# A pair's second norm written by two ScalarE activations with a scale and a bias per row, in place of two VectorE operations

## The diff under test

VectorE now makes only the bias, minus the mean times the reciprocal deviation, a value per row (`o.nb`). ScalarE waits for it and writes the second norm as scale times row plus bias, one activation per block, and counts `fin_xn2` itself. ScalarE's next instruction, the high part, and the stores of the rows still wait for `fin_xn2`.

```diff
@@ def first / second of ScalarE @@
             if s == 4:
+                act.wait_ge(fin_nb, q + 1)
+                for m in range(w):
+                    ins = a.activation(o.tok[:, m, 0:D], o.tok[:, m, D:2 * D], ACT.Identity, bias=o.nb[:, m:m + 1],
+                                       scale=o.rstd[:, m:m + 1])
+                ins.then_inc(fin_xn2, 1)
                 act.wait_ge(fin_xn2, q + 1)
                 a.activation(o.xn2_hl[:, 0, 0:w, :], o.tok[:, 0:w, 0:D], ACT.Copy, scale=HSCALE).then_inc(fin_xn2_hi, 1)
@@ def second of VectorE @@
                 step(v_.reciprocal(o.rstd[:, 0:w], o.sd2[:, 0:w]), q)
-                for m in range(w):
-                    ins = v_.tensor_scalar(o.tok[:, m, 0:D], o.tok[:, m, D:2 * D], o.mv[:, m, 0:1], o.rstd[:, m:m + 1],
-                                           ALU.subtract, ALU.mult)
-                ins.then_inc(fin_xn2, 1)
+                v_.scalar_tensor_tensor(o.nb[:, 0:w], o.mv[:, 0:w, 0], -1.0, o.rstd[:, 0:w], ALU.mult, ALU.mult
+                                        ).then_inc(fin_nb, 1)
```

More of the change, by code:

```diff
@@ L391, in build @@
     f_ss, f_nr, f_nc, f_rn, f_sd2, f_rstd = (small(2) for _ in range(6))
+    f_nb = small(2)
     f_bn = [small(6) for _ in range(2)]
@@ L473, in build @@
     fin_dve, fin_scaled = sem("fin_dve"), sem("fin_scaled")
-    fin_mix, fin_relu, fin_ss, fin_nr, fin_var, fin_sd2, fin_xn2, fin_xn2T, fin_xn2T_out, fin_xn2_hi, fin_xn2_lo = (
-        sem(n) for n in ("fin_mix", "fin_relu", "fin_ss", "fin_nr", "fin_var", "fin_sd2", "fin_xn2",
+    fin_mix, fin_relu, fin_ss, fin_nr, fin_var, fin_sd2, fin_nb, fin_xn2, fin_xn2T, fin_xn2T_out, fin_xn2_hi, fin_xn2_lo = (
+        sem(n) for n in ("fin_mix", "fin_relu", "fin_ss", "fin_nr", "fin_var", "fin_sd2", "fin_nb", "fin_xn2",
                          "fin_xn2T", "fin_xn2T_out", "fin_xn2_hi", "fin_xn2_lo"))
@@ L491, in build @@
     y_st = [sem(f"y_st{k}") for k in range(NY)]
-    Finish = namedtuple("Finish", "x xnT g relu mixed tok xn2_hl xn2T junk ss nr nc rn sd2 rstd bn mv mix_ps tp_ps")
+    Finish = namedtuple("Finish", "x xnT g relu mixed tok xn2_hl xn2T junk ss nr nc rn sd2 rstd nb bn mv mix_ps tp_ps")
     Route = namedtuple("Route", "log diff eq exp cum hot top first sum prb pos drop base place slot low_i high_i low_hot "
@@ L498, in build @@
     pair_fin = Finish(
-        x_t, xnT_t, g_s, relu_h, mixed, tok_t, xn2_hl, xn2T, sq_junk, f_ss, f_nr, f_nc, f_rn, f_sd2, f_rstd, f_bn,
+        x_t, xnT_t, g_s, relu_h, mixed, tok_t, xn2_hl, xn2T, sq_junk, f_ss, f_nr, f_nc, f_rn, f_sd2, f_rstd, f_nb, f_bn,
         f_mv, mix_ps, tp_ps)
@@ L516, in build @@
         one(D), halves(place_of(D)), one(D), one(D), one(D), one(TOKW), halves(reg_c[:, 0:D]),
-        halves(reg_c[:, D:2 * D]), [place_of(D)], *(place_of(1) for _ in range(6)), [place_of(6)], one(2),
+        halves(reg_c[:, D:2 * D]), [place_of(D)], *(place_of(1) for _ in range(7)), [place_of(6)], one(2),
         bank[3][:, 0:D].rearrange("p (m d) -> p m d", m=1), halves(bank[5][:, 0:D]))
```

## What the kernel has to compute

```python
def _layernorm(x, axis=-1, eps=1e-05):
    m = jnp.mean(x, axis=axis, keepdims=True)
    v = jnp.var(x, axis=axis, keepdims=True)
    return (x - m) / jnp.sqrt(v + eps)
...
xn = _layernorm(x, axis=-1)
x = x + _L0_gnn_ref(xn, L0_gnn_W, L0_gnn_b, src, dst) + _L0_mix_ref(xn[None], L0_mix_w_qkv, L0_mix_w_out, L0_mix_b_out)[0]
x = x + _L0_ffn_ref(_layernorm(x, axis=-1)[None], L0_ffn_gate_w, ...)[0]
```

## The kernel as it stood

| what | before |
|---|---|
| time, median of 3 (lowest to highest) | 1359.1 us (1356.52 to 1361.74) |
| the profiled execution: its time, its span | 1362.75 us, 1361.6 us |
| busy share of the span: TensorE, VectorE, ScalarE, GpSimd | 93%, 82%, 64%, 65% |
| the operation taken out, L2566 on VectorE | 49 times, median 412 ns |
| its first and last start | 397.9 us, 1027.9 us |
| idle time of ScalarE before L1448, ended by L2566 | 34.1 us in 24 waits |

### Profiler output for the unedited kernel

The page is one execution under the profiler, slowest core; times in us unless marked ns, Lnnn a source line. Parts: engine busy times, 40 slices in busy tenths (PEclk is TensorE's granted clock), DMA queues, the critical chain, the costliest instruction groups (busy, mean ns, idle before and its releaser), DMA issues. The chain is left out here.

```text
span 1361.6 us, 37421 instructions
## 1 busy us (share of the span) xinstructions
PE 1264.5 (93%) x13672; PEld 1062.3 (78%) x13674; DVE 1116.0 (82%) x2034; ACT 867.0 (64%) x2034; POOL 886.0 (65%) x686
## 2 busy tenths in 40 slices
PE   4899999976899999999999999999997989899996
PEld 3466666644789999998999988999883979889986
DVE  7999999988877887888888898888863786767776
ACT  4688888866546666666665666666653667574654
POOL 6557774144188888888888888872025587867574
PEclk9899999987989999999999999999999999999999
DMA  9211111005854355556445456532114443442220
GB/s 299 70 48 52 48 45 39 28 16 176 233 104 89 78 99 106 106 102 136 90 103 117 92 99 140 106 72 68 51 48 141 143 144 100 125 142 83 88 74 23
DMA packets 96024, 133.53 MB, mean 98 GB/s; under 512 B 15990, under 2 KB 72718, under 8 KB 95841
## 3 DMA queue, kind: packets, MB, share of 16 engines
q0 software_dynamic: 45536, 64.03, 23.6%
q1 hardware_dynamic: 50320, 67.33, 15.0%
HBM read 92.87 MB, written 47.45 MB: 103 GB/s over the span
## 5 line engine op out<-in xcount | busy, mean ns | idle before, releaser
L1801 PE MATMUL bank<-reg_b,reg_a 128*128 128x256 f16 x4214 | 567.2, 274 | 2.0 <-ACT reg_a L1377 1.9
L1377 ACT ACTIVATE reg_a<-bank 128x392 f16<-128x392 f32 x688 | 329.8, 497 | 225.3 <-PE bank L1793 217.1
L2109 DVE TENSOR_TENSOR reg_c<-iota_v,reg_c 128x2048 f16<-128x2048 f16 (+1 forms) x274 | 358.3, 1324 | 82.0 <-PE bank L1793 77.1
L1069 POOL DMA_INDIRECT reg_a<-h_rows,reg_w x204 | 381.9, 1872 | 62.2 <-issue 62.2
L1801 PEld LDWEIGHTS bank<-reg_b,reg_a 128*128 128x128 f16 x4214 | 378.0, 98 | 40.8 <-issue 2.6
L1793 PE MATMUL bank<-reg_a,reg_c 128*128 128x98 f16 x2752 | 231.1, 209 | 11.7 <-ACT reg_a L1377 4.3
L1793 PEld LDWEIGHTS bank<-reg_a,reg_c 128*128 128x128 f16 x2752 | 190.5, 99 | 27.2 <-issue 12.9
L2109 DVE TENSOR_TENSOR reg_a<-iota_h,reg_c 128x1568 f16<-128x1568 f16 x172 | 166.6, 969 | 0.0
L998 POOL DMA_INDIRECT slot_rows<-reg_c x46 | 62.3, 1354 | 97.3 <-PE bank L1801 79.1
L2065 PE MATMUL bank<-w_hi,hid_hi 128*128 128x256 f32 (+1 forms) x368 | 107.4, 292 | 11.1 <-DVE w_lo L2804 5.8
L2067 PE MATMUL bank<-w_hi,hid_lo 128*128 128x256 f32 (+1 forms) x368 | 104.8, 285 | 0.0
(11 more groups left out here) (408 smaller groups left out, 2412.0 us busy)
## 6 DMA issues: line engine op xcount, KB each, us to landing
reg_b<-in_L_ffn_w SPq DMA_DIRECT2D x16, 1024.0 KB, 6.4
h_rows<-reg_b POOLq DMA_DIRECT2D x14, 896.0 KB, 10.7
tok_rows<-reg_e SPq DMA_DIRECT2D x24, 512.0 KB
x_t<-in_x SPq DMA_DIRECT2D x24, 256.0 KB
xnT_t<-xnT_rows SPq DMA_DIRECT2D x24, 256.0 KB
out<-reg_e SPq DMA_DIRECT2D x24, 256.0 KB
reg_a<-h_rows,reg_w POOLq DMA_INDIRECT x216
xnT_rows<-xnT_t SPq DMA_DIRECT2D x13, 256.0 KB, 2.0
```

The costliest lines, as they stand in the source:

```text
L1069: ins = g.indirect_dma_start(out=acc[i % 2][m][k], out_offset=None, in_=h_rows, in_offset=at, compute_op=ALU.add)
L1377: return a.activation(AT[k].rearrange("p h (w t) -> p h w t", w=2)[:, :, :, s * GROUP:(s + 1) * GROUP], tile_ps[bk][:, 0:GROUP * 2 * NB].r ...
L1801: ins = t_.matmul(agg_ps[k][:, 0:D], AT[k][:, h, :], h_all[:, half, h, :], start=(first and h + half == 0), stop=(last and h == NB - 1 and ...
L2109: return v_.tensor_tensor(out.rearrange("p t (v u) -> p t v u", u=2), iota.rearrange("p (v u) -> p v u", u=2).unsqueeze(1).to_broadcast(sh ...
```

## Timing with the edit

The kernel needs nearly the same time, 0.32% more.

The changed kernel took 1366.63 us (median of 29 runs, 1361.55 to 1370.79). The kernel before, run beside it, took 1362.61 us (1356.52 to 1370.3, 29 runs). The ratio is 1.0032, 95% interval 1.0020 to 1.0044: 4.4 us slower, between 2.7 and 6.0 (the two medians alone differ by 4.0).

What follows compares the result with a forecast made beforehand. The prediction took TensorE to bound the main phase, busy 98.28 of 100 us. It summed 1359.1 + 3 (ScalarE's delay) - 1 (VectorE's earlier compares) + 0.2 (tail) to about 1361 us, range 1354 to 1367 us.

Steps and rivals of the forecast that it cites:

- No change that counts: Whole kernel: about 1361 us against 1359.1; chance of staying within 0.5% 0.78, slower by over 0.5% 0.14.
- TensorE bounds the main phase, so VectorE's saving is slack: Main phase: VectorE spared 0.7 us a pair, 16 us over 24 pairs, nearly all of it slack.
- The strongest way to the faster side: Main phase: VectorE's 0.7 us a pair comes through by half, giving 1351 us; chance of over 0.5% faster 0.08.
- VectorE's earlier compares give back about 1 us: Main phase: VectorE's earlier index compares return about 1 us of the cost of ScalarE's delay.
- A delay of ScalarE reaches TensorE: Main phase, behind the high part: later back-to-back evacuations cost TensorE 0.1 to 0.2 us a pair, 2 to 4 in all.
- The activation was priced at 0.42 us: ScalarE's two new 128 by 256 activations: 0.42 us each by the last block's activation, 0.84 us a pair.
- The 0.67 us less of waiting: ScalarE before the norm work: waits only for the small product, some 0.7 us less than its earlier 1.29 us.
- The tail: After the main phase, nothing hides the chain: VectorE's 0.41 us becomes 0.16 plus 0.42 us, 0.2 us more.

## Afterwards

### Why the prediction was right, and which of its sizes were off

| activations a pair in the main phase | ScalarE time a pair | stretch of pairs | TensorE busy, idle in it |
|---|---|---|---|
| none, norm left out | 0 | 617.8 us | 612.3, 5.5 us |
| one with scale and bias, VectorE does the other block | 0.60 us | 621.3 us | 613.9, 7.4 us |
| two plain copies | 0.72 us | 621.4 us | 614.4, 7.0 us |
| none, VectorE does both blocks (the kernel before), two traces | 0 | 621.9, 621.7 us | 614.2, 7.7 and 614.0, 7.7 us |
| two with scale and bias (the change), and the same with the tail as before | 1.09 us | 625.2, 625.4 us | 615.6, 9.6 and 615.8, 9.6 us |
| four with scale and bias | 2.08 us | 635.5 us | 618.9, 16.7 us |

The stretch of pairs runs from the first pair's square root to the last pair's. An evacuation is ScalarE's move of adjacency tiles out of PSUM, for which TensorE's next matmuls wait. ScalarE's time is what the activations take together on the engine.

**The main cause.** The change is 4.4 us slower (ratio 1.0032, 1.0020 to 1.0044) because it puts 1.09 us of ScalarE's time per pair ahead of evacuations, and in some pairs TensorE then stands waiting for these. The stretch of pairs grew by 3.3 us from trace to trace (3.5 by the means of two traces each, 621.8 and 625.3), TensorE's idle time in it by 1.9 us, and its busy time, for the same matmuls, by 1.4 us, because the clock was at the lower level in one more place. Doubling the activations added another 10.3 us to the stretch; making them plain, 408 ns each in place of 594, took it back to 621.4 us. So the added time of ScalarE is the cause, and not the new handoff or VectorE's earlier work, which were the same with plain copies.

**No change that counts: right.** The forecast was 1361 us against 1359.1, 2 us or 0.15% slower, with a range of 1354 to 1367. Measured were 1366.63 us against 1362.61 for the kernel before in as many runs. The difference of 4.4 us is twice the forecast one, and 2 us lies under its interval of 2.7 to 6.0. The time is in the range, near its upper end, partly because the kernel before is itself 3.5 us slower by this median than by its first three runs.

**TensorE bounds the main phase, so VectorE's saving is slack: right.** VectorE's busy time fell by 14.1 us, and its idle time before its compares rose from 82.0 to 93.9 us. The strongest way to the faster side, in which half of that saving comes through, did not happen with the change. The forecast that VectorE's earlier compares give back about 1 us held: TensorE's waits for VectorE in the stretch of pairs went from 2.6 to 1.4 us. With VectorE relieved and ScalarE not loaded, the stretch of pairs was 4.0 us shorter, so the slack was not worthless. How much of this is VectorE's relief and how much ScalarE's earlier start wasn't separated.

**A delay of ScalarE reaches TensorE: the right mechanism, in fewer pairs.** The forecast had 2 to 4 us for it, and about 1 us given back. In the stretch of pairs TensorE's waits for evacuations rose from 5.1 to 8.1 us, by 3.0, and with the waits for VectorE counted its idle time rose by 1.9, close to the net 2. That is in part luck, because two sizes behind it were wrong in opposite directions; and the clock, which the forecast put at nothing, came on top.

- The activation was priced at 0.42 us, from another activation of the same shape. It took 0.594 us, and the two together 1.09 in place of 0.84. The row taken as the price was of an activation with a constant scale; this one reads a scale and a bias per row. The trace of before had the right price: the first norm (L1225), written in this very form, has a median of 607 ns in 49 activations. Here is its row, in the view of that line:

```profile
L1225 ACT ACTIVATE xn_t<-reg_a,ln_nb,ln_rs x49: 585/607/612, 27.3 to 303.6; 128x256 f32 x40, 128x256 f32<-128x256 f32 x9
```

The Trainium skill, in "ScalarE: Activation LUTs", section "What ACT_TABLE_LOAD costs", gives 186 ns plus 0.833 ns per element with constants, and about 93 ns more for each per-partition pointer operand. For 256 elements with two such operands that is an estimate of 585 ns, and 399 ns without. The traces agree to 9 ns: 594 and 408 ns, a difference of 186 ns for two operands.

- For this reason the high part started 0.40 us later in the pair compared above, and not 0.15 to 0.2. The 0.67 us less of waiting was as forecast (34.1 to 18.0 us over 24 pairs).
- The forecast took the delay of one pair, the one at 609 us, and multiplied it by 24. That pair is not typical. Of the 23 steps from one pair's root to the next, 13 are as long as before to 0.02 us; there ScalarE catches up before TensorE has to stand. New waits of 0.39 to 0.47 us stand in four pairs, and two waits that were long already (1.64 and 1.79 us) became 2.15 and 2.14. Before these two, ScalarE also loads an activation table for the square root (1283 ns each, L1445).
- Behind the second of these waits 1.5 us went to the clock: the same matmuls took 4.77 us, at a granted clock of 0.50 for most of them, and 3.24 us before, at 1.00. The forecast had no term for the clock. Past the first 30 us of the stretch of pairs, the clock was at the lower level nowhere with the norm left out, at one place in each trace of the kernel before (819 and 818 us), with one block each (977 us) and with plain copies (984 us), and at two with the change (818 and 978 us), with and without its tail; with four activations it was at two, for twice as long at the second. It fell each time behind a wait of TensorE of 1.64 to 3.13 us, but not behind every wait of that kind: in the kernel before it stayed at 1.00 behind the one of 1.79 us. So one more low place goes with the change in these traces, and whether it does so in every execution isn't shown.
- In the range where it was tried, the cost in the stretch rose faster than the time added: two plain copies (0.72 us) cost 3.6 us over none, the two real ones (1.09 us) 7.5, four (2.08 us) 17.7.

**The tail: right in kind, half in size.** 0.2 us was forecast, from 0.42 us of activation. It took 0.60 us, and the tail grew by 0.4 us, from 12.9 to 13.3. With the tail alone put back the ratio stayed at 1.0036 (1.0019 to 1.0052), so this term is too small for the times to show.

**What stays open.** 3.5 and 0.4 us make 3.9 of the measured 4.4, which lies inside its interval of 2.7 to 6.0. The experts' stretch was 3.0 us longer in the trace of the changed kernel. Over six traces with the same experts' work it lay at 331.4 and 331.2 (before), 334.4 (the change), 335.4 (the change, tail put back), 331.9 (four activations) and 328.6 us (one block each, on another chip). Four activations load ScalarE more and yet left the experts at 331.9 us, so the stretch doesn't follow the added work; but the two traces with just the change's two activations are the two longest, and why is open. What sets the pairs with a wait apart from the 13 without a cost isn't known.

### What to carry to other kernels

Before work goes from a busy engine to one with a lower busy share, look at the place it lands on: what runs behind it on that engine, and whether the bounding engine already waits there for a moment. Look in several pairs or iterations and not in one: here most of them hid the added work, and a few paid for all. Price a moved operation from a row with the same kind of operands and not only the same shape; a per-row scale and bias added 186 ns to a 408 ns activation. To judge a change of a third of a per cent, find marks in the trace that repeat within a few tenths of a microsecond; here they showed in a few traces what the times of whole runs could only just show.

### What the hardware showed that was not expected

- An activation on 128 by 256 float32 took 594 ns with a scale and a bias per row and 408 ns as a plain copy, in otherwise the same kernel.
- With ScalarE busy for 65% of the span, 1.0 us more of its time a pair cost 10.3 us over 23 pairs. It was not spread evenly: 14 steps from pair to pair grew by at most 0.11 us, and six by 0.97 to 1.11 us.
- Nearly the same wait of TensorE was followed by a granted clock of 0.50 in one kernel and of 1.00 in another: 0.50 behind 1.82 us with one block each and behind 1.76 us with plain copies, 1.00 behind 1.79 us in the kernel before. The lower level cost 1.5 us in the changed kernel, 4.77 us against 3.24 for the same 42 matmuls.
- TensorE's granted clock dips briefly around the start of the experts, and not in the same way each time. It was 1.00 from 1020 to 1060 us in both traces of the kernel before, 0.90 and 0.92 in two parts of it (1020 to 1036 and 1036 to 1060 us) in the trace of the changed kernel, 1.00 and 0.93 with four activations, whose experts took 331.9 us, and 0.89 and 1.00 with one block each, whose experts' stretch was the shortest of all. So a dip there did not by itself decide how long the experts took.
